# Queries and keys projected per pair of heads, scores contracted over 64 rows on two row halves

**Trace summary.** The page is one execution under the profiler, slowest core; times in us unless marked ns, Lnnn a source line. Parts: engine busy times, 40 slices in busy tenths (PEclk is TensorE's granted clock), DMA queues, the critical chain, the costliest instruction groups (busy, mean ns, idle before and its releaser), DMA issues.

```text
span 1503.1 us, 25262 instructions
## 1 busy us (share of the span) xinstructions
PE 1371.3 (91%) x8219; PEld 1064.4 (71%) x8219; DVE 1134.4 (75%) x1395; ACT 893.6 (59%) x2158; POOL 22.4 (1%) x20
## 2 busy tenths in 40 slices
PE   2657689999999999999998999999999999999994
PEld 1312267778877787768876787768877788889894
DVE  3498898888887889688887889688887887664321
ACT  1434337765766567665767567665767566566661
POOL 0000000000000000000000000000000000000000
PEclk9987689999999999999999999999999999999995
DMA  3231372545735473535635473535635472536422
GB/s 81 86 113 47 126 140 85 121 129 114 164 90 132 113 157 106 106 128 123 150 93 130 113 160 102 106 129 124 149 94 128 113 158 97 104 71 129 89 36 53
DMA packets 242733, 168.70 MB, mean 112 GB/s; under 512 B 175280, under 2 KB 212384, under 8 KB 242592
## 3 DMA queue, kind: packets, MB, share of 16 engines
q1 hardware_dynamic: 242592, 166.92, 46.9%
HBM read 120.21 MB, written 46.68 MB: 111 GB/s over the span
## 4 chain that ended last, share of the span: by engine, by line
PE 71%; DVE 9%; issue 7%; DMA 6%; ACT 4%; SPq 3%; DVEq 0%; ACTq 0%; POOL 0%
PE O L739 12%; PE S L716 12%; PE Y L635 11%; PE X L676 7%; PE PT L725 6%; PE Q L707 6%; PE X L686 5%; PE X L695 4%; DMA Bb<-bc_rows 3%; DVE bx L1078 3%; PE X L614 2%; DVE bx L1089 2%; PE X L668 1%; PE X L625 1%; DMA attn_rows<-attn 1%
## 5 line engine op out<-in xcount | busy, mean ns | idle before, releaser
L915 ACT ACTIVATE Pm<-S,nmax 128x256 f32<-128x256 f32 x512 | 236.1, 468 | 118.0 <-DVE nmax L1205 116.9
L739 PEld LDWEIGHTS O<-v,PTs 128*128 128x128 f32 x2048 | 269.6, 194 | 49.5 <-issue 37.7
L1082 DVE TENSOR_TENSOR_SCAN bx<-dA,bx 128x1024 f32<-128x1024 f32 x128 | 293.4, 2292 | 13.5 <-DVE bx L1078 0.5
L1205 DVE TENSOR_REDUCE nmax<-S 128x2 f32<-128x512 f32 x256 | 174.7, 682 | 166.2 <-PE S L716 166.1
L635 PE MATMUL Y<-bx,cst 128*128 128x512 f32 x512 | 259.6, 638 | 26.9 <-DVE bx L1089 26.9
L716 PE MATMUL S<-hT,qs 128*128 128x256 f32 x1024 | 266.7, 383 | 0.0
L739 PE MATMUL O<-v,PTs 128*128 128x64 f32 x2048 | 264.4, 273 | 0.7 <-DMA v<-mixed_rows 0.7
L635 PEld LDWEIGHTS Y<-bx,cst 128*128 128x128 f32 x512 | 98.2, 201 | 133.4 <-issue 90.3
L854 ACT ACTIVATE dA<-dt,a_neg 128x510 f32<-128x510 f32 x256 | 166.8, 711 | 40.7 <-DVE bx L1082 34.7
L922 ACT ACTIVATE PTs<-PT 128x512 f32<-128x512 f32 x256 | 152.9, 597 | 58.6 <-PE PT L725 58.6
L716 PEld LDWEIGHTS S<-hT,qs 128*128 128x128 f32 x1024 | 176.9, 193 | 13.6
(11 more groups left out here) (122 smaller groups left out, 1263.4 us busy)
## 6 DMA issues: line engine op xcount, KB each, us to landing
Bb<-bc_rows SPq DMA_DIRECT2D x64, 512.0 KB, 4.5
Cb<-bc_rows SPq DMA_DIRECT2D x64, 512.0 KB, 4.6
mixed_rows<-V SPq DMA_DIRECT2D x64, 256.0 KB, 2.6
v<-mixed_rows SPq DMA_DIRECT2D x64, 256.0 KB, 5.4
attn_rows<-attn SPq DMA_DIRECT2D x64, 256.0 KB, 4.0
A2b<-attn_rows SPq DMA_DIRECT2D x64, 256.0 KB, 5.6
proj_rows<-V SPq DMA_DIRECT2D x32, 256.0 KB, 4.1
P<-proj_rows SPq DMA_DIRECT2D x32, 256.0 KB, 6.7
```

What stands on the lines that cost most here:

```text
L739: last = nc.tensor.matmul(O[:, o:o + DH], PTs[:, i % 2, jt, it * P:(it + 1) * P], v[:, s, jt * H + h, :], start=(jt == 0), stop=(jt == 1))
L915: last = nc.scalar.activation(Pm[:, i % 2, it, :], S[i % 2][:, it * L:(it + 1) * L], ACT.Exp, bias=nmax[:, i % 2, it:it + 1], accum_out=ls ...
L1082: nc.vector.tensor_tensor_scan(flat, dA[:, c % 2].rearrange("p j s t -> p (j s t)"), flat, 0.0, ALU.mult, ALU.add).then_inc(s_scan.sem, 1)
L1205: nc.vector.tensor_reduce(nmax[:, i % 2, :], S[i % 2][:, :].rearrange("p (i j) -> p i j", i=2), AX.X, ALU.max, negate=True).then_inc(s_mx. ...
```

**Old kernel.**

| what | value |
|---|---|
| median of 3 runs | 1499.07 us (1497.51 to 1502.63) |
| the profiled execution's own time | 1504.85 us |
| its span in the profile | 1503.1 us |
| TensorE matmul (PE) busy | 1371.3 us, 91%, 8219 records |
| TensorE weight load (PEld) busy | 1064.4 us, 71% |
| VectorE (DVE) busy | 1134.4 us, 75% |
| ScalarE (ACT) busy | 893.6 us, 59% |
| granted TensorE clock, mean | 0.953 |
| chain that ended last | PE 71%, DVE 9%, issue 7%, DMA 6%, ACT 4% |
| of it, the scores (PE S) and the projection (PE Q) | 12% and 6% |

**Task.**

```python
q = jnp.einsum('btc,hdc->bhtd', x, Wq)            # x: (16, 256, 128), Wq, Wk: (16, 64, 128)
k = jnp.einsum('btc,hdc->bhtd', x, Wk)
...
scores = jnp.einsum('bhid,bhjd->bhij', q * scale, k)   # scale = 64 ** -0.5
probs = jax.nn.softmax(scores, axis=-1)
attn = jnp.einsum('bhij,bhjd->bihd', probs, v)
```

**Change tried.** The weights of queries and keys are kept apart, two heads of 64 rows above each other (`wq_t`, `wk_t`). One projection gives Q with the queries of a pair of heads in its left half and the keys in its right half; head e of the pair stands on rows 64e to 64e+63. The scores of both heads are then issued together, after the attention matmuls and the projection of the slot instead of before them, and only in every other slot. The row maximum is taken one slot ahead of its head and no longer two. `hT2` is given back once the projections have read it. The table of steps has new slots in most of its lines (four of them are shown).

```diff
-        m_qk = sb("m_qk", [P, H, DM])
+        wq_t = sb("wq_t", [P, H // 2, P])
+        wk_t = sb("wk_t", [P, H // 2, P])
...
-        plan(0.0, ("M2", "gate"))
-        plan(0.0, ("M1", "start"))
+        plan(0.5, ("M2", "gate"), sync=0.0)
+        plan(0.5, ("M1", "start"))
...
-        plan(4.5, ("M1", "chunk", 0), scalar=1.0, sync=1.5)
-        plan(5.5, ("M1", "times_c", 0))
+        plan(4.5, ("M1", "chunk", 0), scalar=0.5, sync=1.0)
+        plan(4.5, ("M1", "times_c", 0))
...
                     else:
+                        stage, a0 = (wq_stage, wk_stage)[(i - 4) // 2], 4 * (i % 2)
                         for j in range(4):
-                            h = 4 * (i - 4) + j
-                            last = nc.tensor.matmul(X[:, j * P:(j + 1) * P], wq_stage[:, h, :], wk_stage[:, h, :],
-                                                    start=True, stop=True)
+                            last = nc.tensor.transpose(X[:, j * P:(j + 1) * P], stage[:, a0 + j, :], ident)
...
             def project_q(k, n):
 
-                s, h = divmod(2 * n, H)
-                if h == 0:
+                s, a = divmod(n, H // 2)
+                if a == 0:
                     pe.wait_ge(s_hT2.sem, s_hT2.at(k, s + 1))
+                if isinstance(k, int) and k == 0:
+                    pe.wait_ge(su_act.sem, su_act.at(0, 11))
                 pe.wait_ge(s_qs.sem, s_qs.at(k, n))
-                for j in range(2):
-                    last = nc.tensor.matmul(Q[:, j * L:(j + 1) * L], m_qk[:, h + j, :], hT2[:, s * L:(s + 1) * L],
+                for j, w in enumerate((wq_t, wk_t)):
+                    last = nc.tensor.matmul(Q[:, j * L:(j + 1) * L], w[:, a, :], hT2[:, s * L:(s + 1) * L],
                                             start=True, stop=True)
                 last.then_inc(s_q.sem, 1)
 
-            def scores(k, i):
-                s = i // H
-                pe.wait_ge(s_qs.sem, s_qs.at(k, i // 2 + 1))
-                pe.wait_ge(s_ex.sem, s_ex.at(k, i - 1))
+            def scores(k, n):
+
+                pe.wait_ge(s_qs.sem, s_qs.at(k, n + 1))
+                pe.wait_ge(s_ex.sem, s_ex.at(k, 2 * n))
                 for it in range(2):
-                    last = nc.tensor.matmul(S[i % 2][:, it * L:(it + 1) * L], qs[:, i // 2 % 2, i % 2, it * P:(it + 1) * P],
-                                            hT2[:, s * L:(s + 1) * L], start=True, stop=True)
-                last.then_inc(s_sc.sem, 1)
+                    for e in range(2):
+                        rows = slice(e * DH, (e + 1) * DH)
+                        last = nc.tensor.matmul(S[e][:, it * L:(it + 1) * L], qs[rows, n % 2, 0, it * P:(it + 1) * P],
+                                                qs[rows, n % 2, 1, :], start=True, stop=True)
+                        if it:
+                            last.then_inc(s_sc.sem, 1)
...
                     if is_pair(k):
                         turn_probs(k, n)
-                    if is_pair(k2):
-                        scores(k2, n2)
                     for stage, *a in steps("tensor", i):
...
                     if n4 % 2 == 0 and is_pair(k4):
                         project_q(k4, n4 // 2)
+                    if n2 % 2 == 0 and is_pair(k2):
+                        scores(k2, n2 // 2)
...
-                dve.wait_ge(s_sc.sem, s_sc.at(k - 1, H * (s + 1)))
+                dve.wait_ge(s_q.sem, s_q.at(k - 1, H // 2 * (s + 1)))
                 nc.vector.tensor_copy(hT2[:, s * L:(s + 1) * L], hT2n[:, s * L:(s + 1) * L]).then_inc(s_hT2.sem, 1)
...
             def body(b):
                 for i in range(SLOTS):
-                    k2, n2 = head(b, i + 2)
-                    if is_pair(k2):
-                        row_max(k2, n2)
+                    k1, n1 = head(b, i + 1)
+                    if is_pair(k1):
+                        row_max(k1, n1)
```

More of the change, by code:

```diff
@@ L168, in build @@
         ob = sb("ob", [P, 2, DM])
-        wq_stage = V2[0:DH, :, :].rearrange("p r d -> p (r d)").rearrange("p (h c) -> p h c", h=H)
-        wk_stage = A2b[0:DH, :, :].rearrange("p r d -> p (r d)").rearrange("p (h c) -> p h c", h=H)
+        qk_stage = V2[:, :, :].rearrange("p r d -> p (r d)")
+        wq_stage = qk_stage[:, 0:H * DH].rearrange("p (a c) -> p a c", c=DM)
+        wk_stage = qk_stage[:, H * DH:2 * H * DH].rearrange("p (a c) -> p a c", c=DM)
         vst = v[:, :, :, :].rearrange("p s r d -> p (s r d)")
@@ L248, in plan @@
                     PLAN[e].append((at.get(e, time), step))
-        plan(0.0, ("M2", "gate"))
-        plan(0.0, ("M1", "start"))
-        plan(1.5, ("M2", "project"))
-        plan(2.5, ("M2", "residual"), sync=6.0, gpsimd=0.5)
+        plan(0.5, ("M2", "gate"), sync=0.0)
+        plan(0.5, ("M1", "start"))
+        plan(1.0, ("M2", "project"))
+        plan(2.0, ("M2", "residual"), sync=3.0, gpsimd=0.0)
         plan(4.0, ("M2", "scale"))
-        plan(4.5, ("M2", "transpose"))
+        plan(3.5, ("M2", "transpose"), scalar=4.5)
@@ L256, in build @@
         plan(0.0, ("A2a", "attn", 0))
         plan(0.0, ("A2a", "store", 0, 3))
-        plan(0.0, ("A2a", "read", 0))
-        plan(1.0, ("A2a", "spread", 0))
+        plan(2.0, ("A2a", "read", 0))
+        plan(6.5, ("A2a", "spread", 0))
         plan(7.0, ("A2a", "z", 0, 0), scalar=7.5)
[L261 to L265, removed]
@@ L266, in build @@
-        plan(5.5, ("A0", "gates", 1))
+        plan(8.0, ("A2a", "z", 0, 1))
+        plan(9.5, ("A2a", "z", 0, 2))
+        plan(10.5, ("A2a", "z", 0, 3))
+        plan(11.5, ("A2a", "out", 0), vector=12.0, sync=11.0)
+        plan(4.5, ("A0", "gates", 0))
+        plan(5.0, ("A0", "gates", 1), scalar=5.5)
         plan(6.5, ("A0", "rank", 1))
         plan(7.0, ("A0", "rank", 2))
-        plan(7.5, ("A0", "rank", 3))
-        plan(8.0, ("A0", "rank", 4))
-        plan(9.0, ("A0", "rank", 5))
@@ L272, in build @@
-        plan(10.0, ("A0", "rank", 6))
+        plan(8.0, ("A0", "rank", 3))
+        plan(8.5, ("A0", "rank", 4))
+        plan(10.0, ("A0", "rank", 5))
+        plan(10.5, ("A0", "rank", 6))
         plan(10.5, ("A0", "rank", 7))
[L274 to L277, removed]
+        plan(10.5, ("A0", "top2"), scalar=8.5)
+        plan(6.0, ("A0", "values", 0), scalar=5.5)
@@ L278, in build @@
+        plan(2.5, ("A0", "keep", 0))
+        plan(6.5, ("A0", "values", 1))
         plan(3.0, ("A0", "keep", 1))
-        plan(7.5, ("A0", "values", 2))
+        plan(8.5, ("A0", "values", 2))
         plan(3.0, ("A0", "keep", 2))
[L281 to L294, removed]
-        plan(14.0, ("A0", "mix", 3), scalar=14.5)
[L296 to L331, removed]
+        plan(9.0, ("A0", "values", 3))
+        plan(4.0, ("A0", "keep", 3))
+        plan(11.5, ("A0", "turn"))
+        plan(6.0, ("A0", "refetch"))
@@ new lines, in build @@
+        plan(12.0, ("A0", "spread", 0))
+        plan(12.5, ("A0", "mix", 0))
+        plan(9.0, ("A0", "put", 0))
+        plan(12.5, ("A0", "spread", 1))
+        plan(13.0, ("A0", "mix", 1), scalar=13.5)
+        plan(9.5, ("A0", "put", 1))
+        plan(13.0, ("A0", "spread", 2))
+        plan(13.5, ("A0", "mix", 2), scalar=14.0)
+        plan(7.5, ("A0", "put", 2))
+        plan(14.5, ("A0", "spread", 3))
+        plan(14.0, ("A0", "mix", 3), scalar=14.5)
+        plan(10.5, ("A0", "put", 3))
@@ new lines, in build @@
+        plan(14.5, ("A0", "spread", 4))
+        plan(14.5, ("A0", "mix", 4), scalar=15.0)
+        plan(13.0, ("A0", "put", 4))
+        plan(15.0, ("A0", "spread", 5))
+        plan(16.0, ("A0", "mix", 5), scalar=16.5)
+        plan(14.0, ("A0", "put", 5))
+        plan(16.5, ("A0", "spread", 6))
+        plan(17.0, ("A0", "mix", 6), scalar=18.0)
+        plan(18.5, ("A0", "put", 6))
+        plan(18.5, ("A0", "spread", 7))
+        plan(19.0, ("A0", "mix", 7), scalar=19.5)
+        plan(24.0, ("A0", "put", 7))
@@ new lines, in build @@
+        plan(11.5, ("A0", "fetch", 0))
+        plan(28.0, ("A0", "fetch", 1))
+        plan(18.0, ("M0", "norm"), sync=0.0, gpsimd=10.5)
+        plan(19.5, ("M0", "scale"))
+        plan(20.0, ("M0", "transpose"))
+        plan(19.0, ("A2b", "attn", 1), sync=25.5)
+        plan(25.5, ("A2c", "store", 0, 0))
+        plan(31.5, ("A2c", "store", 0, 1))
+        plan(31.5, ("A2c", "store", 0, 2))
+        plan(2.5, ("A2b", "store", 1, 0))
+        plan(3.0, ("A2b", "store", 1, 1))
+        plan(10.5, ("A2b", "store", 1, 2))
@@ new lines, in build @@
+        plan(13.0, ("A2b", "store", 1, 3))
+        plan(13.0, ("A2b", "read", 1))
+        plan(20.0, ("A2b", "spread", 1))
+        plan(21.5, ("A2b", "z", 1, 0), scalar=22.5)
+        plan(21.0, ("M0", "project", 0))
+        plan(22.5, ("A2b", "z", 1, 1), scalar=23.5)
+        plan(24.0, ("M0", "project", 1))
+        plan(24.5, ("A2b", "z", 1, 2), scalar=25.5)
+        plan(26.0, ("A2b", "z", 1, 3))
+        plan(27.0, ("A2b", "out", 1), vector=28.5, sync=28.0)
+        plan(23.5, ("M0", "conv", 0))
@@ L332, in build @@
         plan(24.0, ("M0", "silu", 0))
```

(81 more changed lines are left out.)

**Outcome.** Change in run time: -3.3%.

The changed kernel takes 1448.31 us (1445.89 to 1452.65, four runs) against 1498.29 us before: a ratio of 0.9666, with a 95% interval of 0.9631 to 0.97. That is 50 us less.

The account below looks back on a forecast made before the run. The prediction took TensorE to bound the kernel where the change acts. Overlapping scores would save 83 us over 128 pairs, of which it counted 48 us, giving 1451 us, range 1415 to 1500.

Parts of the forecast that it names:

- TensorE bounds the kernel in the middle: From 700 to 1000 us TensorE is busy 291.38 of 300 us, its chain running between matmul groups with no gap.
- Three overlaps in eight records, so 1.08 us for a pair: In a pair's scores, records on separate row halves overlap: 5 x 0.215 = 1.08 us instead of 1.72, saving 0.65 us.
- 83 us saved on TensorE: Scores on TensorE: the 0.65 us saved for a pair, over 128 pairs, is 83 us.
- A bit over half of the saving kept, 48 us: Whole run: 48 of the 83 us count, as VectorE takes over some waits and other chains bind both ends.
- No overlap at all leaves the time near 1500 us: Scores on TensorE: if the two row halves do not overlap at all, the time stays near 1500 us.
- The way to slower: Scores wait for the pair's exponentials, late row maximum stalls TensorE: 1.0 us more per pair, about 1545 us; slower's chance 0.16.

**Why the prediction was right, and where its reckoning was not.**

**Main cause.** The gain comes from the two row halves of TensorE working at the same time. With the new order and table but full rows the kernel took 1501.18 us; with the row halves as well it takes 1448.31 us; with both heads on one half it took 1540.82 us. Two score records start at the same moment, and a pair's scores moved the chain by 1.06 us instead of 1.73 us.

**TensorE bounds the kernel in the middle: right.** It was busy 291.38 of 300 us before and is busy 291.21 of 300 us after, so what it saved came out as time.

**Three overlaps in eight records, so 1.08 us for a pair: the size came out by luck, its making was wrong.** The prediction let records overlap only with a direct neighbour of the other half. The traces show four steps of two records each, and 1.06 us. Exchanging the loops, so that one head's four records follow the other's, left the time at 1451.51 us, although one overlap in eight would have cost up to 55 us. Four steps of 0.215 us are 0.86 us. The other 0.20 us go with each block over 64 rows: with the projection put between the two heads, four such records alone took 1.06 us instead of 0.86 us, and with both heads on one half eight took 1.92 us instead of 1.73 us. Two errors of the reckoning cancelled, one overlap too few and a price left out.

The Trainium skill, "TensorE: Matmul & The Clock Gate", Part 3 (packing small matmuls), has matmuls on different tiles of the array run concurrently, and the trace agrees (two starts at 609.9 us). The Trainium skill, "TensorE: Matmul & The Clock Gate", section "Why this matters for your kernels", has a single matmul over 32 rows take as long as one over 128. For 64 rows the trace agrees inside a block: on one half the records follow each other after about 0.22 us, as over all rows. The price sits at the change between all rows and 64 rows, where the block's first record lasts 480 ns and not 376 ns.

**83 us saved on TensorE: too much.** Its busy time fell by 69.4 us in all, and by 60.3 us against the kernel with the new order and full rows, which is what the row halves save. The term that was left out is the neighbour: the prediction counted the scores alone, and the block behind a pair's scores got dearer. These chain lines (start, us, what) are the changed kernel's and then those of the new order with full rows: the same four gate records (X L660, X L659) take 1.07 us behind 64 rows and 0.88 us behind all rows.

```profile
616.28 1.06 PE S L721 x8
617.35 1.07 PE X L660 x4
```

```profile
634.32 1.73 PE S L717 x8
636.04 0.88 PE X L659 x4
```

With both heads on one half the turning of probabilities took 0.59 us behind the scores, and 0.44 us behind a block over all rows. With 0.15 to 0.19 us for each of 128 pairs that is an estimate of 19 to 24 us, taken off the 128 x 0.67 = 86 us that the scores themselves save: 62 to 67 us, near the measured 60.3 us. The trace of the kernel before already had this price, behind another block over 64 rows (X L695), where the attention matmuls (O) take 1.03 us instead of 0.84 us:

```profile
434.42 3.77 PE X L695 x32
438.19 1.03 PE O L739 x8
...
443.16 1.72 PE Y L635 x4
444.88 0.84 PE O L739 x8
```

**A bit over half of the saving kept, 48 us: the net is close, the share was too low.** Against the kernel with the new order and full rows the changed one gained 52.9 us, almost nine tenths of the 60.3 us that were really there; a saving set too high and a share set too low cancelled. That the forecast of 1451 us lies within 3 us of the result is therefore luck in good part. TensorE was idle for 17.2 us more than before, one half of it with the new order (8.5 us) and the other with the row halves (8.7 us).

Part of that is the tail, which the new order lengthened from 201.1 to about 213 us, with or without row halves. In it the row halves gain nothing. The changed kernel waits there for a copy of turned probabilities 12 times (10.1 us, against 6.7 us with full rows and none before), as the waits of TensorE from 1238 us to the end show:

```profile
PE PT L731 <- ACT PTs L927: 10.1, 12, 1.5
```

From 1340 to 1400 us, in the tails of both, TensorE is also less busy and gets a lower clock (0.86) than with full rows (1.00). The first line is the changed kernel's:

```profile
1340.00:1400.00 60.00, 52.08 (x353) 42.70 (x351) 13.52 (x21) 31.88 (x95) 0.00 (x0) 0.86 0.22 45
1340.00:1400.00 60.00, 59.20 (x467) 54.81 (x466) 20.40 (x26) 37.00 (x104) 0.00 (x0) 1.00 0.56 107
```

**No overlap at all leaves the time near 1500 us: too low.** With both heads on one half, and so without overlap, the kernel took 1540.82 us, 39.6 us more than with full rows. The price of the 64-row blocks and of their neighbours was left out here too.

**The way to slower: it exists, and the changed kernel avoids it.** A pair's scores do wait for the exponentials of the pair before. With the old table, the scores at the start of the slot and the row maximum two slots ahead, TensorE stood idle ahead of the scores for 137.7 us, 97 times, and the kernel took 1689.11 us. In the changed kernel that wait is gone (0.2 us idle ahead of the group). Which of place, table and row maximum does this isn't parted. The row maximum directly before its exponential, which the prediction feared, did no visible harm: with it and full rows the kernel took 1501.18 us, no more than before.

**What to carry to other kernels.**

When TensorE is full and a contraction has 64 rows, put two of them on the two row halves, with separate banks as here, and issue them in one block; the order inside the block made no difference here. Count the price of going from all rows to 64 and back, 0.2 us for the block and 0.15 to 0.19 us for the one behind it: without overlap the half rows made the kernel 39.6 us slower. Keep full-row work out of that block: one projection between the two heads turned the gain of 50 us into a loss of about 100 us (1604.95 us against 1503.85 us for the kernel before beside it). Issuing two heads at once also ties them to the buffers of two heads, so try the block after work that does not depend on them; that the place alone is what helps isn't shown.

**What the runs showed of the hardware.**

- A block of matmuls over 64 rows between blocks over 128 rows took 0.20 us more than its records' steps: 1.06 us for four records on one half, 1.06 us for eight on two halves and 1.92 us for eight on one half, with steps of 0.215 us for a record. The block behind it was dearer too, though it went over all rows: 0.59 against 0.44 us, 1.07 against 0.88 us, 1.03 against 0.84 us.
- Records for the two halves ran two by two also where one half's four were written ahead of the other's four (1451.51 us), but not across four records over all rows (1604.95 us).
- Where TensorE stood idle more often the granted clock fell too: 0.91 to 0.93 with 263 to 266 of 300 us busy, against 0.99 to 1.0 with 291 to 292 of 300 us busy.
